# Attention heads: operands built two heads ahead, turns behind tiles 1 and 3, kT copied by ScalarE

**Profile.** How to read it: one execution, slowest core, us unless ns; L and a number is a source line. 1 busy time by engine, 2 the same in 40 slices (tenths; PEclk the granted TensorE clock), 3 DMA queues, 4 the chain that set the end, 5 groups by cost and what they waited for, 6 DMA issues and landing times.

```text
span 501.3 us, 8761 instructions
## 1 busy us (share of the span) xinstructions
PE 405.6 (81%) x2696; PEld 282.4 (56%) x2696; DVE 353.3 (70%) x522; ACT 295.5 (59%) x477; POOL 196.2 (39%) x347
## 2 busy tenths in 40 slices
PE   1779999697999946368878888888888569999995
PEld 1557779686878836134444444444444458666664
DVE  4777765547863378599989999999999266533333
ACT  3534341632222244388988989899889634766640
POOL 1665631304330011763333334434333700387760
PEclk9989999797999989555565555555565577999998
DMA  8710000000000039299999999999999500553402
GB/s 292 320 65 20 1 1 1 1 0 0 1 2 0 1 74 213 39 159 188 181 185 193 189 181 193 187 185 191 185 195 189 85 1 1 200 184 133 160 2 84
DMA packets 148472, 56.18 MB, mean 112 GB/s; under 512 B 137040, under 2 KB 145104, under 8 KB 147808
## 3 DMA queue, kind: packets, MB, share of 16 engines
q1 hardware_dynamic: 148448, 55.87, 50.8%
HBM read 21.19 MB, written 1.11 MB: 45 GB/s over the span
## 4 chain that ended last, share of the span: by engine, by line
PE 47%; DVE 21%; DMA 13%; issue 11%; ACT 5%; POOL 2%; SPq 0%; DVEq 0%; POOLq 0%; ACTq 0%
DMA pT<-pu 11%; DVE smax L1011 8%; PE psum L1128 7%; PE psum L1129 6%; PE psum L1130 6%; PE psum L1415 5%; PE psum L1177 5%; PE psum L1394 3%; PE psum L1395 3%; PE psum L1148 3%; PE psum L1291 3%; ACT pu L725 2%; PE psum L1307 2%; DVE pl L796 2%; DMA toki<-in_tok 2%
## 5 line engine op out<-in xcount | busy, mean ns | idle before, releaser
L725 ACT ACTIVATE pu<-psum,smax,qsh 128x1024 uint16<-128x1024 f32 x128 | 153.4, 1201 | 21.5 <-POOL smax L357 14.6
L1011 DVE TENSOR_REDUCE smax<-psum 128x1 f32<-128x1024 f32 x128 | 153.5, 1219 | 12.8 <-PE psum L1307 10.8
L1307 PE MATMUL psum<-kT,qT 64*128 64x512 bf16 x256 | 76.5, 597 | 27.7 <-ACT pu L725 22.8
L1291 PEld LDWEIGHTS psum<-vint,pT 128*128 128x128 f16 x1024 | 46.8, 105 | 69.9 <-issue 47.3
L1291 PE MATMUL psum<-vint,pT 128*128 (+1 forms) x1024 | 61.3, 178 | 13.2 <-DMA pT<-pu 13.1
L357 POOL TENSOR_SCALAR smax<-smax,nqsh 128x1 f32<-128x1 f32 x120 | 31.8, 265 | 99.5 <-DVE smax L1011 99.3
L596 POOL TENSOR_TENSOR hp<-hp,wb 128x512 f32<-128x512 f32 x32 | 40.8, 1283 | 45.9 <-DMA wb<-router_rows 33.5
L839 DVE TENSOR_TENSOR prod<-gate_s,psum 128x512 f32<-128x512 f32 x34 | 23.3, 684 | 43.0 <-POOL gate_s L472 16.1
L1103 DVE TENSOR_TENSOR hp<-sq,psum 128x512 f32<-128x512 f32 x32 | 22.0, 688 | 31.3 <-PE psum L1415 28.5
L1307 PEld LDWEIGHTS psum<-kT,qT 64*128 64x128 bf16 x256 | 13.5, 101 | 42.5 <-ACT pu L725 31.3
L1148 PE MATMUL psum<-idf,xn 128*128 128x128 f32 x64 | 14.9, 424 | 27.0 <-DVE xn L814 25.5
(11 more groups left out here) (207 smaller groups left out, 898.3 us busy)
## 6 DMA issues: line engine op xcount, KB each, us to landing
wb<-router_rows SPq DMA_DIRECT2D x16, 512.0 KB, 3.7
cps<-in_cpw SPq DMA_DIRECT2D x3, 1024.0 KB, 12.4
X<-in_x SPq DMA_DIRECT2D x2, 512.0 KB, 4.1
craw<-in_ctx_t SPq DMA_DIRECT2D x1, 1024.0 KB, 7.8
tab<-in_table SPq DMA_DIRECT2D x1, 1024.0 KB, 10.5
side<-in_upper SPq DMA_DIRECT2D x1, 1024.0 KB, 14.5
e1raw<-in_rwg_t SPq DMA_DIRECT2D x2, 512.0 KB, 8.1
e1raw<-in_rw_t SPq DMA_DIRECT2D x2, 512.0 KB, 9.0
```

The source lines that it names most:

```text
L725: act.activation(part(pu, n, t), scores[slot(n, t)], ACT.Exp, bias=smax[t % 4][:, 1:2], scale=qsh[n % 3][:, t:t + 1], accum_out=zsum[n % 3 ...
L1011: dve.reduce_max(smax[t % 4][:, 0:1], scores[slot(n, t)], AX.X).then_inc(S["reduced"], 1)
L1291: mm = pe.matmul(mixed[:, t * HD:(t + 1) * HD], p[:, c * P:(c + 1) * P], vint[:, c, bass.ds(h * HD, HD)], start=c == 0, stop=c == NT - 1)
L1307: mm = pe.matmul(scores[slot(n, t)][:, b * HALF:(b + 1) * HALF], qT[n % 3][rows, t * P:(t + 1) * P], kT[n % 3][rows, :], start=True, stop= ...
```

**Starting point.**

- time, median of 3 runs: 502.78 us (502.09 to 503.25)
- the profiled execution's own time: 503.07 us
- its span: 501.3 us
- busy over the span: PE 81%, DVE 70%, ACT 59%, POOL 39%
- busy in 295 to 319 us (two heads and a bit): PE 20.38, DVE 23.34, ACT 21.75, POOL 9.40 of 24 us
- granted TensorE clock, mean; in 295 to 319 us: 0.771; 0.50

**Task.**

```python
q = (x @ Wq + bq).reshape(1, B * N, H, hd)          # B*N = 1024, H = 16, hd = 16
kv = (cond @ Wkv + bkv).reshape(1, -1, 2, H, hd)
k, v = (kv[:, :, 0], kv[:, :, 1])
...
q = _fq_sym(q, axis=-1)                             # rounded to steps of max/127
k = _fq_sym(k, axis=-1)
v = _fq_sym(v, axis=2)
attn = jnp.einsum('bhqd,bhkd->bhqk', q, k)
attn = jax.nn.softmax(attn.astype(jnp.float32), axis=-1)
attn = _fq_unsigned(attn, axis=-1)                  # rounded to steps of max/255
out = jnp.einsum('bhqk,bhkd->bhqd', attn, v)
...
return out @ Wp + bp
```

**Patch.** GpSimd builds `xq` and `xk` for head h + 2 while it works on head h, behind offsets 3 and 4 (q) and 5 and 6 (k), each after the turn that reads the old contents; the two integer arrays are padded for one head more, and the operands of head 2 are built ahead of the loop. TensorE turns the next head's q behind tile 1 (before: 4) and its k behind tile 3 (before: 6). VectorE copies `qT` behind its maximum of tile 2 (before: 4). The copy to `kT` goes from VectorE, behind its maximum of tile 6, to ScalarE, behind its exponential of tile 4. The counts that are waited for follow.

```diff
@@ -183,7 +183,7 @@
         shift = place("", "shift", [P, NT], FP32)
         rstd = place("", "rstd", [P, NT], FP32)
         eps = place("", "eps", [P, 1], FP32)
-        kparts = place("", "kparts", [P, NT, 3, D + HD], BF16)
+        kparts = place("", "kparts", [P, NT, 3, D + 2 * HD], BF16)
         vint = place("", "vint", [P, NT, D], FP16)
         sv = place("", "sv", [P, NK], FP32)
         rsv = place("", "rsv", [P, NK], FP32)
@@ -223,7 +223,7 @@
         at["B"] = base
         at["P"] = at["B"]
         qraw = place("B", "qraw", [P, NT, D], FP32)
-        qint = place("B", "qint", [P, NT, D + HD], BF16)
+        qint = place("B", "qint", [P, NT, D + 2 * HD], BF16)
         qmax = place("B", "qmax", [P, NT, HEADS], FP32)
         qs = place("B", "qs", [P, NT, HEADS + 1], FP32)
         qrs = place("B", "qrs", [P, NT, HEADS], FP32)
@@ -532,17 +532,20 @@
                     pool.wait_ge(S["reduced"], g0 + t + 1)
                     pool.sem_inc(S["offset_passed"], 1)
                     offset(pool, n, t)
-                    if t == 0:
-
-                        pool.wait_ge(S["prepped"], 2 * h + 2)
-                    if t in (0, 1):
-                        queries(h + 1, int(t > 0))
                     if t == 2:
 
                         pool.wait_ge(S["exped"], 8 * (h - 1))
                         scales(h + 1, (n + 1) % 3)
+                    if t == 3:
+
+                        pool.wait_ge(S["prepped"], 2 * h + 3)
                     if t in (3, 4):
-                        keys(h + 1, int(t > 3))
+                        queries(h + 2, int(t > 3))
+                    if t == 5:
+
+                        pool.wait_ge(S["prepped"], 2 * h + 4)
+                    if t in (5, 6):
+                        keys(h + 2, int(t > 5))
 
             for q in range(2):
                 keys(0, q)
@@ -555,9 +558,9 @@
             pool.wait_ge(S["prepped"], 2)
             for q in range(2):
                 queries(1, q)
-            scales(1, 1)
             for q in range(2):
                 keys(1, q)
+            scales(1, 1)
             pool.wait_ge(S["q_ready"], 2)
 
             pool.wait_ge(S["norm_ready"], 12)
@@ -579,6 +582,13 @@
             low(wdl[:, :, :], wdraw[:, :, :], wdh[:, :, :], 5, "moe_low")
             low(wul[:, :], wuraw[:, :], wuh[:, :], 6, "moe_low")
             pool.memset(e2[:, :, 1, :], 0.0).then_inc(S["moe_low"], 1)
+
+            pool.wait_ge(S["prepped"], 3)
+            for q in range(2):
+                queries(2, q)
+            pool.wait_ge(S["prepped"], 4)
+            for q in range(2):
+                keys(2, q)
             with pool.Fori(0, (HEADS - 1) // 3) as i:
 
                 for n in (1, 2, 3):
@@ -724,6 +734,9 @@
                     act.wait_ge(S["maxed"], g0 + t + 1)
                     act.activation(part(pu, n, t), scores[slot(n, t)], ACT.Exp, bias=smax[t % 4][:, 1:2],
                                    scale=qsh[n % 3][:, t:t + 1], accum_out=zsum[n % 3][:, t:t + 1]).then_inc(S["exped"], 1)
+                    if t == 4:
+                        act.wait_ge(S["prepped"], 2 * h + 4)
+                        copy(kT[(n + 1) % 3][:, :], half(operand, 0), "kT_ready")
 
 
             act.activation(smax[3][:, 0:1], eps[:, :], ACT.Exp).then_inc(S["act_own"], 1)
@@ -753,7 +766,7 @@
             root(3)
             normalise_rest(3)
 
-            act.wait_ge(S["built"], 8 * (HEADS + 1))
+            act.wait_ge(S["built"], 8 * HEADS + 14)
             for q in range(4):
                 norm_highs(("norm", 3, q))
             n = FIRST[("router", 0)]
@@ -1013,12 +1026,9 @@
 
                         dve.wait_ge(S["reduced"], t + 1)
                         offset(dve, n % 3, t)
-                    if t == 4:
+                    if t == 2:
                         dve.wait_ge(S["prepped"], 2 * h + 3)
                         dve.tensor_copy(qT[(n + 1) % 3][:, :], operand).then_inc(S["qT_ready"], 2)
-                    if t == 6:
-                        dve.wait_ge(S["prepped"], 2 * h + 4)
-                        dve.tensor_copy(kT[(n + 1) % 3][:, :], half(operand, 0)).then_inc(S["kT_ready"], 1)
                     if t == 2 and not begin:
                         head_inverse(h - 1, (n - 1) % 3)
                     if t == 5 and not begin:
@@ -1279,7 +1289,7 @@
             def prepare_keys(h):
 
                 pe.wait_ge(S["qT_ready"], 2 * h + 2)
-                pe.wait_ge(S["built"], 8 * h + 8)
+                pe.wait_ge(S["built"], 8 * h + 6)
                 prepare(xk, NT // 2)
 
             def mix(i, n, t):
@@ -1312,9 +1322,9 @@
 
                             pe.wait_ge(S["head_out"], h)
                         mix(i, n, t - 7)
-                    if t == 4:
+                    if t == 1:
                         prepare_queries(h + 1, False)
-                    if t == 6:
+                    if t == 3:
                         prepare_keys(h + 1)
```

**Forecast.** No engine is full; a chain of waits through the transposing DMA bounds each head at 10.95 us. Lengthening the score-slot loop gives about 11.85 us, 0.75 us for each of 15 heads, 11 us: 513.5 us, range 504 to 518.5.

**Effect.** New time over old: 1.016, so slower.

The changed kernel takes 509.76 us (median of 4 runs, 508.49 to 513.31) against 502.43 us before (now of 4 runs as well): 1.016 times as long, 95% interval 1.0104 to 1.0216. It is slower by 7.3 us.

The account below looks back on a forecast made before the run.

Parts of the forecast that it names:

- the loop through the transposing DMA: Attention heads: maximum 0, exponentials 0 and 1, transposing DMA (4.49 us), mix, next head's scores and first maximum; 10.95 us a head.
- The kT copy was on no critical chain, so VectorE's relief brings nothing: VectorE: neither operand-bank copy lies on the 10.95 us chain, so taking off the kT copy (0.41 us) gives only idle time.
- Scores 2 come 0.25 us later behind the turn: TensorE: with the query turn (1.01 us) behind tile 1, scores of tile 2 begin about 0.25 us later.
- The qT copy makes exponential 3 about 0.75 us later: VectorE: the qT copy (0.69 us) ahead of the maximum of tile 3 makes exponentials 3 and 4 about 0.75 us later.
- the maximum of tile 3 feeds exponentials 3 and 4: VectorE to ScalarE: this one maximum feeds both exponentials, which then come about 0.75 us later.
- ScalarE's copy fills a hole and gives back at most 0.1 us: ScalarE: the kT copy (0.60 us) behind exponential 4 meets a 0.55 us hole; exponential 6 gains at most 0.1 us back.
- 10.95 + 0.25 + 0.75 - 0.1, about 11.85 us a head, 0.75 us more in each of 15 heads: Score-slot loop: the sum for one head's period; 0.75 us counted for each of 15 heads, 11 us in all.
- The first term: The 10.95 us that one attention head lasts before the change, from which the sum for the score-slot loop starts.
- GpSimd's work is off the chain; up to 1 us for the copies ahead of the loop: GpSimd: building two heads ahead only frees its time; two more heads' copies ahead of the loop may cost up to 1 us.
- The other side: slack would absorb the qT copy: Slack of exponentials 3 and 4 absorbs the qT copy, relieved VectorE gives up to 6 us: 497 us; chance of faster 0.13.

**Why the forecast of a slower kernel held, and where its sizes were off.**

The main cause of the 7.3 us: in the changed kernel the turn of the next head's q stands in TensorE's order ahead of the scores of tile 2 (scores 2), and the copy to qT in VectorE's order ahead of the maximum of tile 3. Both lie on the loop over the three score slots: the exponential of tile 6 frees the slot for scores 1 of the next head; scores 2, the maxima of tiles 2 and 3 and the exponential of tile 3 follow; that exponential frees the slot for scores 6, and behind these come the product into O, the maximum of tile 6 and its exponential. Joined, the two moves make this loop 11.59 us long, above the 10.95 us of the loop through the transposing DMA that set the pace before. With the turn put behind tile 2 and all else as changed, the kernel took 502.98 us. A kernel that only builds two heads ahead took 501.72 us, and 511.98 us with these two moves added.

The sizes below are read from start to start on the timelines. A plain head is one behind the first three at which the program's loop over three heads doesn't go round; its period was 10.82 to 11.08 us before and is 11.59 to 11.60 us in the changed kernel. These are the rows of the kernel before, 309 to 321 us; the maximum of tile 2 is the third of the group at 310.79, so it starts at 310.79 + 3.57 - 1.22 = 313.14:

```profile
309.67 1.20 ACT L725 ACTIVATE pu<-psum,smax,qsh 128x1024 uint16<-128x1024 f32 x1
...
310.79 3.57 DVE L1011 TENSOR_REDUCE smax<-psum 128x1 f32<-128x1024 f32 x3 [0.16 <-PE psum L1307]
...
312.49 0.61 PE L1307 MATMUL psum<-kT,qT 64*128 64x512 bf16 x2 [0.54 <-ACT pu L725]
...
313.87 0.61 PE L1307 MATMUL psum<-kT,qT 64*128 64x512 bf16 x2 [0.46 <-ACT pu L725]
...
314.52 2.41 DVE L1011 TENSOR_REDUCE smax<-psum 128x1 f32<-128x1024 f32 x2
...
316.25 1.20 ACT L725 ACTIVATE pu<-psum,smax,qsh 128x1024 uint16<-128x1024 f32 x1
```

Exponential 6 of the head before starts at 309.67, exponential 3 at 316.25, and exponential 6 of this head at 320.64. In the changed kernel the same four starts are 312.54 (exponential 6), 316.26 (maximum 2), 319.78 (exponential 3) and 324.13 (exponential 6). In the kernel that builds two heads ahead and has the turn alone moved behind tile 1 they are 310.52, 314.24, 317.17 and 321.52.

Point by point:

- *The kT copy was on no critical chain, so VectorE's relief brings nothing.* Right. With kT copied by VectorE again and all else as changed, plain heads took the same 11.59 us. (The copy is not quite absent: between 285 and 345 us of the kernel before it holds 0.7% of the chain.) VectorE's busy time fell by 3.7 us, and its idle time before the maxima rose from 12.8 to 19.2 us.
- *Scores 2 come 0.25 us later behind the turn.* Right. From exponential 6 to the maximum of tile 2 took 3.72 us in the changed kernel (312.54 to 316.26) against 3.47 us before (309.67 to 313.14). But the turn alone behind tile 1 left plain heads at 11.00 us and cost 504.35 - 501.72 = 2.6 us in all (a kernel that builds two heads ahead, with and without the turn moved). In a plain head the 0.25 us was inside what the DMA loop left free; there it counts only with the other move.
- *The qT copy makes exponential 3 about 0.75 us later.* Right in direction, too large: this is a term that was mis-sized. From the maximum of tile 2 to exponential 3 took 3.52 us in the changed kernel (316.26 to 319.78) and 2.93 us with the turn alone moved (314.24 to 317.17), where the copy still stood behind the maximum of tile 4. So the copy of 0.68 us costs 0.59 us. Against the kernel before it is only 0.41 us (3.11 us, 313.14 to 316.25), because there the maximum of tile 3 was waiting for its scores: it starts 0.65 us behind their start (313.87 to 314.52), as the maximum of tile 2 does (312.49 to 313.14). The maxima of tiles 2 and 3, with the short reciprocal between them, stand 1.38 us apart before, 1.25 us with the turn alone moved (314.24 to 315.49), and 1.85 us with the copy (316.26 to 318.11). The prediction also says that the maximum of tile 3 feeds exponentials 3 and 4; each tile's exponential waits for its own maximum, and both maxima stand behind the copy.
- *ScalarE's copy fills a hole and gives back at most 0.1 us.* Right: exponential 3 to exponential 6 took 4.35 us after, 4.35 us with the turn alone moved (317.17 to 321.52), where ScalarE copies nothing, and 4.39 us before. Exponential 5 could start 0.47 us behind the start of the 0.58 us copy, and exponential 6 waited for its maximum, not for ScalarE, though by 0.13 us only: it starts 1.33 us behind exponential 5 (322.80 to 324.13), and with no wait between them exponentials start 1.20 us apart.
- *10.95 + 0.25 + 0.75 - 0.1, about 11.85 us a head, 0.75 us more in each of 15 heads.* The first term was too large as well: 10.95 us was the period that the DMA loop set, and it was taken as the slot loop's own length. With the turn alone moved the slot loop takes 3.72 + 2.93 + 4.35 = 11.00 us; without the turn's 0.25 us it would have been about 10.75 us before, which is an estimate from these stretches. From there the turn's 0.25 and the copy's 0.59 us give the 11.59 us that a plain head took. The later heads where the loop over three heads goes round grew by 0.32 to 0.40 us only, so the mean is 0.51 us over 14 heads, 7.2 us instead of 11 us.
- *GpSimd's work is off the chain; up to 1 us for the copies ahead of the loop.* Right: with the building two heads ahead alone the kernel took 501.72 us, 0.9976 times before (interval 0.9949 to 1.0002).
- *The other side: slack would absorb the qT copy.* It was nearly true of each move alone: plain heads of 11.00 us with the turn alone moved, and of 11.16 to 11.18 us with the qT copy ahead of the maximum of tile 3 but the turn behind tile 2. It wasn't of the two together.

The Trainium skill ("Trainium Architecture — The Big Picture", section "Inside one NeuronCore") says that each engine has its own instruction stream and that the engines meet only through semaphores. The trace agrees: the changed kernel's scores 2 start at 315.61, 0.95 us behind the start of the turn, while the exponential that frees their slot started at 313.73; 1.35 us behind such a start the scores before them could go (312.54 to 313.89), which would be 315.08. Nothing in the data held them back, only the order of one stream.

Open: why the first heads of the loop cost more in some orders. With kT on VectorE in the changed order two of them took 13.14 and 13.15 us, and transpositions landed up to 6.3 us after issue, where 4.4 us is the median of later heads; the changed kernel has one long head there, of 12.83 us, and transpositions of up to 6.2 us. This makes about 2.5 us between kernels whose plain heads are alike. It was not isolated. In the queue view of the changed kernel between 240 and 252 us instruction loads are on the DMA engines beside the transpositions:

```profile
q1 hardware_dynamic: 8362, 2.11, 108.0%
q8 instruction: 1, 0.02, 0.5%
q14 instruction: 2, 0.02, 0.3%
```

The Trainium skill ("Runtime: NRT & Kernel Launch", section "Instruction fetch mechanics") says that a sequencer fetches its instructions through a DMA queue of its own, and that a taken branch out of the fetched pages forces such a load. That would fit late transpositions in the first round of the loop, but the kernel before has the same packets between 238 and 250 us and no head of 13 us there, so it is not shown as the cause.

**What to carry to other kernels.**

Where several engines go round loops of nearly equal length, write down each loop with its members and its period before moving work: taking work off an engine shortens nothing if another loop sets the pace, and two moves that do little alone (the first left a plain head at 11.00 us, with the second it took 11.17 us) can together lift a second loop well above the first (11.59 us). A loop that doesn't set the pace can be shorter than the period that the trace shows, so don't start its sum from that period. Put side work such as a turn behind the instruction whose result the next engine is about to need, not ahead of it: one tile later here was worth 6.8 us. When a move adds an instruction in front of another, compare the distances from start to start in the trace rather than adding its duration, and ask of each gap what ended it: the gap before the maximum of tile 3 was a wait for its scores, and took up part of the copy.

**What the runs showed that I had not expected.**

- An instruction added in a chain cost less than its length: a 0.68 us copy lengthened VectorE's distance from one maximum to the next by 0.60 us (1.25 to 1.85) where nothing else held the second maximum, and by only 0.47 us (1.38 to 1.85) against the kernel before, where that maximum was waiting for its scores.
- ScalarE's next exponential started 0.47 us behind the start of a 0.58 us copy (322.33 to 322.80).
- Plain heads of the changed kernel repeat to 0.01 us, while early heads differ by over 1 us between kernels that differ in one copy's engine; totals alone would have blamed or praised the copy for that.
